# New places for the tasks of a turn, on TensorE, ScalarE and VectorE of an eight-core attention and Fourier kernel

## The chip, the cores and the metric

The kernel runs on the 8 cores of one Trainium2 chip. Each core works on 4 of the 32 images, and the cores share nothing. The metric is the device time in microseconds of the slowest core.

## What is computed

```python
x = x + conv3x3(sign(group_norm(x)), sign(w))        # 32 images, 64 x 64, 32 channels, one group per channel
y = group_norm(x)
x1 = window_attention(y[..., :16])                   # windows of 8 x 8 tokens, 4 heads of 4, a position bias
f = rfft2(y[..., 16:])
amp, pha = abs(f) * amp_w + amp_b, angle(f) * pha_w + pha_b
x2 = abs(irfft2(amp * cos(pha) + 1j * amp * sin(pha)))
out = x + concat(x1, x2) @ proj_w.T + proj_b
```

## The kernel before

Each core runs a software pipeline over its images 0 to 3. A ramp prepares images 0 and 1, then come five calls of `turn(prev, cur, nxt, nx2)` on every engine: (None, 0, 1, 2), (0, 1, 2, 3), (1, 2, 3, None), (2, 3, None, None) and (3, None, None, None). I call them turn 0, 1, 2, 3 and the drain. A turn does the attention of image `cur` in 16 units (`CH` = 16), each with 4 windows of 4 heads in one 128 x 512 tile, and between the units the rest of the work of four images: the output of `prev`, the Fourier part of `cur` and `nxt`, the projection of queries and keys of `nx2` and its convolution and norms.

A unit runs over three engines. TensorE writes scores (`scores`, line 655 for the position bias and 658 for the products) into one of two banks `s_ps`, one unit ahead. VectorE finds the maxima (`find_max`, line 1292) and subtracts them (`less_max`, line 1301). ScalarE takes the exponential (`exps`, line 898). TensorE turns the tile (`turn_probs`, line 666) into the only bank `t_ps`, two units later, ScalarE copies it out (`take_turned`, line 904), and TensorE weighs the values with it (`weigh`, line 677), three units later. So TensorE's turning of a unit waits for ScalarE's copy of the one before. Every fourth unit ends a group: ScalarE's `even_heads` (line 922) and VectorE's `odd_heads` (line 1309).

The tasks, with the lines that the profile names:

- TensorE: `transpose_in` (512), `mean` (519), `conv` (530 and, with the edges, 534), `mean_of_means` (541), `mean_of_squares` (547), `project_qk` (555), `transpose_z` (571), `dft_rows` (581), `dft_cols` (594, 599), `values` (612), `inverse_kx` (633), `inverse_ky` (642), `output_rest` and `output_att` (688 to 699), `warm` (711). They share two banks `A` and one `m_ps`, and `take_bank` makes each wait until the engine that read the bank last is done.
- ScalarE: `take_image` (811), `sign` (819), `take_qk` and `first_part` (829, 839), `take_z` (855), `take_u` (864), `take_cosines` (871), `amplitude` (876), `angle` (881), `sines` (886), `take_x2` (893), `take_values` (914). The square root, the arctangent and the sine each need a table of their own, and the exponential behind them needs its own again: two table loads for each.
- VectorE: `negative_mean` (1164), `edges` (1171, 1172), `residual` (1177, 1179), `gather_stats` (1184), `deviation` (1190 to 1192), `variance` (1197), `normalise` (1208), `blocks` (1235), `take_spectrum` (1247 to 1251), `half_turns` (1257, 1258), `invert` (1264, 1267), `take_p` (1275), `finish` (1285), `add_sums`, `invert_sums`, `divide` (1316 to 1334).
- GpSimd runs its own fixed order and isn't touched: `quotient` and `other_parts`, `phase` (1085 to 1095), `alternating` (1041, 1047), `spectrum` (1102 to 1116), `squares` (1057, 1058), `rstd_of` (1021), `amplitudes` (1066 to 1074). SyncE issues the DMAs: queries and keys go out to DRAM (`spread_rows`) and come back in another layout, as do the tokens (`spread_tokens`).

Every engine works through its own program in order, and engines wait for each other by semaphores alone. The order is written by hand. In each engine's `turn`, `run(list, u, image, task)` puts a task at unit `u` into one of three lists, and does nothing if the image is None. `first` runs ahead of the unit's attention steps, `last` behind all, and `side` between them: on TensorE behind `turn_probs` and ahead of `weigh`, on ScalarE behind `exps` and ahead of `take_turned`, on VectorE behind `odd_heads`, right ahead of `last`. Tasks at the same place run in the order of the `run` lines. `at(first, later, last)` picks by turn: its first value in turn 0, the second in turns 1 and 2, the third in turn 3 and the drain:

```python
def slots(cur):
    return lambda first, later, last: first if cur == 0 else last if cur in (B - 1, None) else later
```

## Time and profile before

| | us |
|---|---|
| median of 3 runs | 249.35 (248.89 to 249.99) |
| the profiled execution | 249.97 |
| span of its slowest core, core 6 | 248.2 |
| spans of the eight cores | 244.3 to 248.2 |
| busy on core 6: TensorE, VectorE, ScalarE, GpSimd | 214.6, 192.9, 159.1, 102.3 |

The profile was taken on all eight cores of one execution, and the page and all timelines are those of core 6. The first maximum of a turn marks its start: turn 0 begins at about 43.6 us, turn 1 at 92.70, turn 2 at 145.73, turn 3 at 189.99 and the drain at 230.0. PE, DVE, ACT and POOL are TensorE, VectorE, ScalarE and GpSimd, and PEld is TensorE's loading of weights. The granted clock is 1.00 at 2.4 GHz and 0.50 at 1.2 GHz.

### The profile page before, as it was taken

What the parts mean: (1) busy time and instruction counts of PE and PEld (TensorE: products, weight loads), DVE (VectorE), ACT (ScalarE), POOL (GpSimd) and SP (SyncE); (2) the same over time, 40 slices, a digit from 0 to 9 for tenths busy, and PEclk for the clock granted to TensorE, in tenths of its full rate; (3) what the DMA queues carried; (4) which work ended last, traced back from release to release, by engine and by line L of the source; (5) the groups of instructions that cost most, each with busy time, mean ns of one, the idle gap of its engine ahead of it and who ended that gap; (6) DMA issues with size and microseconds to landing.
All of it is one profiled execution on the core that took longest, in us unless ns stands there. A gap on an engine that the chain in (4) does not pass through costs nothing.

```text
span 248.2 us, 5721 instructions; the slowest of 8 cores (244.3 to 248.2 us)
## 1 busy us (share of the span) xinstructions
PE 214.6 (86%) x2187; PEld 161.3 (65%) x2187; DVE 192.9 (78%) x367; ACT 159.1 (64%) x287; POOL 102.3 (41%) x164
## 2 busy tenths in 40 slices
PE   5678795975997999999997999889998878999891
PEld 1433473664665888777775778678777756877671
DVE  1054697797578889999958699999788989867962
ACT  2246841678766759985734799846769895956500
POOL 0000054788618343595280256691863280420000
PEclk9999999799899799999997999999999999999997
DMA  4990279976899320301799131205994000003003
GB/s 91 258 289 0 66 188 202 235 119 193 232 216 200 63 36 0 95 36 44 227 219 229 52 42 46 85 4 191 228 218 131 3 0 1 3 0 88 3 0 85
DMA packets 24763, 27.39 MB, mean 110 GB/s; under 512 B 14048, under 2 KB 19552, under 8 KB 24736
## 3 DMA queue, kind: packets, MB, share of 16 engines
q1 hardware_dynamic: 24128, 26.57, 44.3%
q10 hardware_dynamic: 608, 0.46, 0.7%
q8 instruction: 17, 0.28, 0.5%
q14 instruction: 10, 0.08, 0.1%
HBM read 17.85 MB, written 9.18 MB: 109 GB/s over the span
## 4 chain that ended last, share of the span: by engine, by line
PE 48%; DVE 20%; ACT 12%; issue 9%; POOL 1%; DVEq 0%; ACTq 0%; POOLq 0%
PE t_ps L666 8%; PE s_ps L655 7%; PE o_ps L677 5%; DVE smax L1292 4%; PE a_ps L633 4%; PE a_ps L594 3%; PE s_ps L658 3%; PE a_ps L555 3%; DVE prob L1301 3%; ACT probT L904 3%; PE a_ps L699 2%; PE a_ps L581 2%; ACT L898 1%; PE a_ps L690 1%; ACT v_op L914 1%
## 5 line engine op out<-in xcount | busy, mean ns | idle before, releaser
L898 ACT ACTIVATE prob<-prob 128x512 f32<-128x512 f32 x64 | 40.4, 631 | 29.8 <-DVE prob L1301 29.5
L1292 DVE TENSOR_REDUCE smax<-s_ps 128x8 f32<-128x512 f32 x64 | 43.4, 678 | 9.0 <-PE s_ps L658 8.9
L666 PE MATMUL t_ps<-c_ident,prob 128*128 128x128 f32 x256 | 40.7, 283 | 9.5 <-ACT probT L904 9.3
L1301 DVE TENSOR_TENSOR prob<-s_ps,smax 128x512 f32<-128x512 f32 x64 | 44.3, 692 | 2.2
L904 ACT ACTIVATE probT<-t_ps 128x512 f32<-128x512 f32 x64 | 37.7, 590 | 12.4 <-PE t_ps L666 12.0
L655 PE MATMUL s_ps<-c_ident,c_middle 128*128 128x128 f32 x256 | 41.2, 284 | 2.1 <-DMA qk_op<-qk_rows 1.8
L655 PEld LDWEIGHTS s_ps<-c_ident,c_middle 128*128 128x128 f32 x256 | 28.4, 145 | 11.7 <-issue 7.4
L666 PEld LDWEIGHTS t_ps<-c_ident,prob 128*128 128x128 f32 x256 | 27.9, 145 | 12.3 <-issue 6.2
L677 PE MATMUL o_ps<-probT,v_op 128*32 128x128 f32 x512 | 27.5, 287 | 0.3 <-ACT probT L904 0.3
L658 PE MATMUL s_ps<-qk_op 96*128 96x128 bf16 x256 | 25.3, 221 | 0.0
L658 PEld LDWEIGHTS s_ps<-qk_op 96*128 96x128 bf16 x256 | 20.0, 98 | 0.7
L1021 POOL TENSOR_TENSOR rstd<-var_eps,minus_half 128x1 f32<-128x1 f32 x4 | 2.2, 554 | 38.7 <-DVE var_eps L1197 33.8
L677 PEld LDWEIGHTS o_ps<-probT,v_op 128*32 128x32 f32 x512 | 10.4, 109 | 11.1 <-issue 9.2
L711 PE MATMUL s_ps<-ones 128*128 128x512 bf16 x49 | 15.3, 454 | 1.0 <-POOL ones L1149 1.0
L898 ACT ACT_TABLE_LOAD x12 | 15.4, 1283 | 0.2
L1102 POOL TENSOR_TENSOR gre<-amp,sc 128x272 f32<-128x272 f32 x4 | 3.0, 761 | 28.2 <-ACT sc L886 28.2
L1324 DVE RECIPROCAL att_r<-sums_of 128x128 f32<-128x128 f32 x16 | 14.0, 914 | 0.1
L1235 DVE TENSOR_SCALAR qk_blocks<-qk_parts,c_first 128x1024 bf16<-128x1024 bf16 (+2 forms) x30 | 13.7, 509 | 0.0
L1164 DVE TENSOR_REDUCE neg_mean<-m_ps 128x1 f32<-128x2 f32 x4 | 0.6, 156 | 15.0 <-PE m_ps L519 15.0
L555 PE MATMUL a_ps<-xn,c_first 128*32 128x256 f32 x128 | 9.3, 439 | 3.2 <-DVE xn L1208 3.2
L633 PE MATMUL a_ps<-c_last,gop 64*128 64x128 f32 x128 | 11.1, 323 | 0.4 <-DVE out_sb L1285 0.4
L633 PEld LDWEIGHTS a_ps<-c_last,gop 64*128 64x128 f32 x128 | 9.4, 222 | 2.2 <-issue 2.2
(152 smaller groups left out, 421.4 us busy)
## 6 DMA issues: line engine op xcount, KB each, us to landing
qk_op<-qk_rows SPq DMA_DIRECT2D x24, 256.0 KB, 9.1
qk_rows<-qk_blocks SPq DMA_DIRECT2D x9, 512.0 KB, 3.2
qk_op<-qk_rows SPq DMA_DIRECT2D x6, 512.0 KB, 7.8
out<-out_sb SPq DMA_DIRECT2D x8, 256.0 KB, 7.6
xin<-x SPq DMA_DIRECT2D x6, 256.0 KB, 8.2
qk_op<-qk_rows SPq DMA_DIRECT2D x8, 192.0 KB, 5.5
qk_rows<-qk_blocks SPq DMA_DIRECT2D x3, 384.0 KB, 6.4
c_last<-in_last SPq DMA_DIRECT2D x1, 977.0 KB, 12.3
```

The source lines that it names most:

```text
L555: last = mm(o[32 * r:32 * r + 32], w[:, g, :], xn[:, r * 2 * T:(r + 1) * 2 * T, :, :].rearrange("p a s w -> p (a s w)"), start=True, stop= ...
L633: last = mm(A[n][:, q * P:(q + 1) * P], gop[rows, q, 1 - part:3 - part, :], inv[rows, part, :], start=part == 0, stop=part == 1)
L655: mm(o[:, r * P:(r + 1) * P], pos_turned, cs["ident"][:, :], is_transpose=True, start=r == 0, stop=False, skip_group_check=True)
L658: last = mm(o[:, r * P:(r + 1) * P], qs, ks, start=False, stop=r == R - 1, skip_group_check=True)
L666: last = nc.tensor.transpose(t_ps[:, r * P:(r + 1) * P], prob[:, u % RING, r * P:(r + 1) * P], cs["ident"][:, :])
L677: last = mm(o_ps[u // GRP % 2][32 * r:32 * r + 32, (u % GRP) * P:(u % GRP + 1) * P], v_op[:, r, u, :], probT[:, u % 2, r * P:(r + 1) * P], ...
L711: mm(s_ps[bank][:, :], ones[:, :], ones[:, :].unsqueeze(1).to_broadcast([P, 4, P]), start=True, stop=True)
L898: a(prob[:, u % RING, :], prob[:, u % RING, :], ACT.Exp).then_inc(sm["prob_ready"], 1)
L904: a(probT[:, u % 2, :], t_ps[:, :], ACT.Copy).then_inc(sm["probT_ready"], 1)
L1292: st.did(v_.tensor_reduce(smax[:, u % 2, :], seg, AX.X, ALU.max))
L1301: v_.tensor_tensor(prob[:, u % RING, :].rearrange("p (a j) -> p a j", j=TOK), seg, smax[:, b, :].unsqueeze(2).to_broadcast([P, 2 * R, TOK] ...
L1324: st.did(v_.reciprocal(att_r[:, cols], sums_of[:, cols]))
```

## The change

The tasks of a turn get other units and other lists (`first`, `side`, `last`) on TensorE, ScalarE and VectorE. No operation, tile, semaphore or DMA is added, removed or altered, and the attention steps, the ramp and the programs of GpSimd and SyncE stay. `first` and `last` may also differ by turn now, as in `at(first, side, last)`. The whole diff:

```diff
--- before.py
+++ after.py
@@ -749,30 +749,30 @@
                 first, side, last = {}, {}, {}
                 at = slots(cur)
                 run(side, 0, prev, lambda: inverse_ky(prev))
-                run(first, 1, cur, lambda: values(cur, 1))
-                run(last, 1, nxt, lambda: transpose_z(nxt))
-                run(first, at(4, 5, 5), nx2, lambda: transpose_in(nx2))
-                run(side, 5, nxt, lambda: dft_rows(nxt))
-                run(last, 5, nx2, lambda: mean(nx2))
+                run(last, 1, cur, lambda: values(cur, 1))
+                run(first, at(2, 1, 0), nxt, lambda: transpose_z(nxt))
+                run(last, at(4, 3, 3), nx2, lambda: transpose_in(nx2))
+                run(side, at(5, 5, 2), nxt, lambda: dft_rows(nxt))
+                run(at(side, side, last), at(5, 5, 6), nx2, lambda: mean(nx2))
                 if cur is None:
                     run(side, 3, prev, lambda: output_rest(prev, 0))
                     run(side, 3, prev, lambda: output_rest(prev, 1))
-                    run(side, 4, prev, lambda: warm(10))
-                    run(side, 6, prev, lambda: output_att(prev, 0))
-                    run(side, 7, prev, lambda: output_att(prev, 1))
+                    run(at(side, first, first), at(4, 6, 5), prev, lambda: warm(10))
+                    run(at(first, side, first), at(5, 6, 7), prev, lambda: output_att(prev, 0))
+                    run(at(side, first, first), 7, prev, lambda: output_att(prev, 1))
                 else:
-                    run(last, at(6, 6, 8), prev, lambda: output(prev, 0))
-                    run(last, at(7, 7, 8), prev, lambda: output(prev, 1))
-                run(last, at(6, 7, 7), nx2, lambda: conv(nx2, 0))
-                run(last, at(6, 9, 9), nx2, lambda: conv(nx2, 1))
-                run(side, 8, nxt, lambda: dft_cols(nxt, 0))
+                    run(at(last, last, side), at(6, 6, 8), prev, lambda: output(prev, 0))
+                    run(at(first, side, last), at(10, 7, 8), prev, lambda: output(prev, 1))
+                run(at(last, last, side), at(6, 7, 8), nx2, lambda: conv(nx2, 0))
+                run(side, at(7, 9, 9), nx2, lambda: conv(nx2, 1))
+                run(at(side, side, last), 8, nxt, lambda: dft_cols(nxt, 0))
                 run(last, 8, nxt, lambda: dft_cols(nxt, 1))
-                run(last, 10, nx2, lambda: mean_of_means(nx2))
-                run(side, at(11, 11, 12), cur, lambda: inverse_kx(cur, 0))
-                run(last, at(10, 12, 12), nx2, lambda: mean_of_squares(nx2))
-                run(last, at(12, 13, 14), cur, lambda: inverse_kx(cur, 1))
-                run(side, 15, nxt, lambda: values(nxt, 0))
-                run(side, 15, nx2, lambda: project_qk(nx2))
+                run(last, at(10, 10, 11), nx2, lambda: mean_of_means(nx2))
+                run(at(first, last, last), at(11, 12, 14), cur, lambda: inverse_kx(cur, 0))
+                run(at(last, first, first), at(10, 13, 12), nx2, lambda: mean_of_squares(nx2))
+                run(at(last, side, last), at(12, 13, 14), cur, lambda: inverse_kx(cur, 1))
+                run(at(side, first, last), at(13, 15, 15), nxt, lambda: values(nxt, 0))
+                run(at(side, side, first), 15, nx2, lambda: project_qk(nx2))
                 for u in range(CH):
                     for step in first.get(u, []):
                         step()
@@ -949,19 +949,19 @@
             def turn(prev, cur, nxt, nx2):
                 first, side, last = {}, {}, {}
                 at = slots(cur)
-                run(first, at(1, 0, 0), nxt, lambda: take_qk(nxt + 1))
-                run(first, at(1, 0, 0), nxt, lambda: first_part(nxt + 1))
-                run(last, 0, prev, lambda: take_x2(prev))
-                run(side, at(1, 4, 3), cur, lambda: take_values(cur, 1))
+                run(at(first, first, side), at(1, 0, 0), nxt, lambda: take_qk(nxt + 1))
+                run(at(first, first, side), at(1, 0, 0), nxt, lambda: first_part(nxt + 1))
+                run(last, at(2, 0, 1), prev, lambda: take_x2(prev))
+                run(at(last, first, first), at(1, 4, 2), cur, lambda: take_values(cur, 1))
                 run(last, at(2, 0, 0), cur, lambda: angle(cur))
-                run(first, at(1, 2, 2), nxt, lambda: take_z(nxt))
-                run(first, 5, nx2, lambda: take_image(nx2))
-                run(first, 6, nxt, lambda: take_u(nxt))
-                run(first, 6, nx2, lambda: sign(nx2))
-                run(first, 8, cur, lambda: sines(cur))
-                run(first, 9, nxt, lambda: take_cosines(nxt))
-                run(side, at(11, 14, 14), nxt, lambda: amplitude(nxt))
-                run(side, 15, nxt, lambda: take_values(nxt, 0))
+                run(first, at(4, 3, 6), nxt, lambda: take_z(nxt))
+                run(first, at(5, 5, 6), nx2, lambda: take_image(nx2))
+                run(at(first, first, side), 6, nxt, lambda: take_u(nxt))
+                run(at(first, side, side), at(6, 7, 7), nx2, lambda: sign(nx2))
+                run(side, at(7, 9, 9), cur, lambda: sines(cur))
+                run(first, at(9, 9, 8), nxt, lambda: take_cosines(nxt))
+                run(at(last, side, side), at(10, 12, 14), nxt, lambda: amplitude(nxt))
+                run(at(side, last, side), 15, nxt, lambda: take_values(nxt, 0))
                 for u in range(CH):
                     for step in first.get(u, []):
                         step()
@@ -1366,32 +1366,32 @@
             def turn(prev, cur, nxt, nx2):
                 first, side, last = {}, {}, {}
                 at = slots(cur)
-                run(side, 0, cur, lambda: invert(cur, 0))
-                run(last, at(2, 0, 0), cur, lambda: invert(cur, 1))
+                run(at(last, first, first), 0, cur, lambda: invert(cur, 0))
+                run(at(last, first, first), at(1, 0, 0), cur, lambda: invert(cur, 1))
                 run(side, 0, prev, lambda: add_sums(prev, 0))
                 run(last, 0, prev, lambda: invert_sums(prev, 0, 0))
-                run(last, 0, prev, lambda: invert_sums(prev, 0, 1))
-                run(last, 1, prev, lambda: divide(prev, 0))
-                run(side, 4, prev, lambda: add_sums(prev, 1))
+                run(last, at(1, 1, 0), prev, lambda: invert_sums(prev, 0, 1))
+                run(at(first, last, last), at(2, 1, 1), prev, lambda: divide(prev, 0))
+                run(at(last, last, side), at(2, 4, 4), prev, lambda: add_sums(prev, 1))
                 run(last, at(5, 5, 7), prev, lambda: divide(prev, 1))
                 run(side, at(5, 5, 6), prev, lambda: invert_sums(prev, 1, 0))
                 run(side, at(5, 5, 7), prev, lambda: invert_sums(prev, 1, 1))
-                run(first, at(3, 3, 3), nxt, lambda: blocks(nxt + 1, 0))
-                run(side, at(3, 6, 6), nxt, lambda: blocks(nxt + 1, 1))
+                run(first, 3, nxt, lambda: blocks(nxt + 1, 0))
+                run(at(first, side, side), at(3, 6, 6), nxt, lambda: blocks(nxt + 1, 1))
                 run(last, at(3, 6, 6), nxt, lambda: blocks(nxt + 1, 2))
                 run(last, 5, nx2, lambda: negative_mean(nx2))
-                run(side, 6, nx2, lambda: edges(nx2))
-                run(first, at(8, 8, 10), prev, lambda: finish(prev, 0))
-                run(side, at(8, 8, 12), prev, lambda: finish(prev, 1))
-                run(last, 8, nx2, lambda: residual(nx2, 0))
-                run(first, at(9, 10, 10), nx2, lambda: residual(nx2, 1))
+                run(at(side, side, last), at(6, 8, 9), nx2, lambda: edges(nx2))
+                run(at(side, first, first), at(8, 8, 10), prev, lambda: finish(prev, 0))
+                run(at(last, side, side), at(10, 8, 13), prev, lambda: finish(prev, 1))
+                run(side, at(7, 8, 10), nx2, lambda: residual(nx2, 0))
+                run(at(first, side, side), at(9, 10, 10), nx2, lambda: residual(nx2, 1))
                 run(last, at(9, 10, 10), nx2, lambda: gather_stats(nx2))
-                run(last, at(10, 9, 9), nxt, lambda: take_spectrum(nxt))
-                run(last, 10, nx2, lambda: deviation(nx2))
-                run(first, at(13, 11, 11), nxt, lambda: half_turns(nxt))
-                run(side, at(11, 14, 14), nx2, lambda: variance(nx2))
-                run(side, at(13, 14, 15), cur, lambda: take_p(cur, 0))
-                run(last, at(12, 14, 14), nx2, lambda: normalise(nx2))
+                run(last, at(10, 9, 10), nxt, lambda: take_spectrum(nxt))
+                run(last, at(10, 12, 10), nx2, lambda: deviation(nx2))
+                run(at(side, first, first), at(11, 13, 12), nxt, lambda: half_turns(nxt))
+                run(at(side, first, first), at(11, 14, 13), nx2, lambda: variance(nx2))
+                run(at(last, side, side), at(13, 14, 15), cur, lambda: take_p(cur, 0))
+                run(last, at(12, 15, 15), nx2, lambda: normalise(nx2))
                 run(last, at(13, 14, 15), cur, lambda: take_p(cur, 1))
                 for u in range(CH):
                     for step in first.get(u, []):
```

## Rows read from the trace of the kernel before

**Rows 1.** The cores: span and mean granted clock of TensorE.
```profile
core 4: 244.3 us, clock 0.988
...
core 6: 248.2 us, clock 0.967
```

**Rows 2.** Stretches of the five turns: length; PE, PEld, DVE, ACT, POOL busy; clock; DMA.
```profile
43.60:92.70 49.10, 42.22 (x409) 31.95 (x409) 38.73 (x72) 35.59 (x60) 30.05 (x46) 0.90 0.74 163
92.70:145.73 53.03, 50.52 (x546) 39.84 (x549) 46.47 (x89) 37.21 (x70) 25.71 (x40) 0.97 0.41 107
145.73:189.99 44.26, 41.82 (x487) 33.60 (x479) 40.35 (x76) 34.06 (x63) 25.54 (x39) 1.00 0.52 131
189.99:230.00 40.01, 36.09 (x428) 28.69 (x427) 34.18 (x58) 29.92 (x54) 13.08 (x24) 1.00 0.06 15
230.00:248.20 18.20, 12.10 (x130) 9.04 (x126) 11.01 (x24) 3.40 (x7) 0.00 (x0) 0.92 0.12 30
```

**Rows 3.** Timeline of TensorE in turn 0: start, length, [idle before, its releaser].
```profile
54.86 1.09 PE L512 MATMUL a_ps<-c_ident,xin 128*128 128x128 f32 x8
...
59.45 0.63 PE L666 MATMUL t_ps<-c_ident,prob 128*128 128x128 f32 x4 [2.84 <-ACT probT L904]
...
80.76 0.35 PE L547 MATMUL m_ps<-dev,c_first 128*128 128x1 f32 x2 [1.94 <-DVE dev L1192]
```

**Rows 4.** One stretch of turn 1, in the columns of rows 2.
```profile
132.80:136.20 3.40, 3.40 (x29) 2.80 (x31) 3.33 (x8) 1.64 (x4) 0.00 (x0) 0.51 1.04 220
```

**Rows 5.** Timeline of TensorE in turns 1 and 2.
```profile
131.98 0.38 PE L541 MATMUL m_ps<-bn,c_first 128*128 128x1 f32 x2 [1.48 <-DVE bn L1184]
...
134.12 2.08 PE L633 MATMUL a_ps<-c_last,gop 64*128 64x128 f32 x16
...
180.90 1.16 PE L633 MATMUL a_ps<-c_last,gop 64*128 64x128 f32 x16
```

**Rows 6.** Timeline of VectorE in turn 1, edges and second addition.
```profile
116.47 0.45 DVE L1171 COPY edge_signs<-signs 32x1122 bf16<-32x1122 bf16 x1
...
129.07 0.69 DVE L1177 TENSOR_TENSOR x<-a_ps,x 128x512 f32<-128x512 f32 x1 [1.91 <-PE a_ps L534]
```

**Rows 7.** Timeline of VectorE, the deviation in turns 0 and 1.
```profile
79.05 0.73 DVE L1191 TENSOR_TENSOR dev<-bn,mean 128x1 f32<-128x1 f32 x1
79.81 0.80 DVE L1192 SCALAR_TENSOR_TENSOR dev<-dev,bn 128x1 f32<-128x1 f32 x1
...
132.59 0.16 DVE L1191 TENSOR_TENSOR dev<-bn,mean 128x1 f32<-128x1 f32 x1
```

**Rows 8.** Timeline of GpSimd, squares in turn 0; spectrum and squares in turn 2.
```profile
79.84 0.76 POOL L1058 TENSOR_TENSOR ss<-sq 128x272 f32<-128x272 f32 x1
...
174.06 0.76 POOL L1102 TENSOR_TENSOR gre<-amp,sc 128x272 f32<-128x272 f32 x1 [5.24 <-ACT sc L886]
...
180.65 0.76 POOL L1058 TENSOR_TENSOR ss<-sq 128x272 f32<-128x272 f32 x1
```

**Rows 9.** Timeline of ScalarE in turn 2, sines and what follows.
```profile
172.03 1.28 ACT L886 ACT_TABLE_LOAD   x1
173.32 0.66 ACT L886 ACTIVATE sc<-arg 128x544 f32<-128x544 f32 x1
...
175.29 0.63 ACT L898 ACTIVATE prob<-prob 128x512 f32<-128x512 f32 x1
175.83 0.58 ACT L904 ACTIVATE probT<-t_ps 128x512 f32<-128x512 f32 x1
```

**Rows 10.** Timeline of TensorE in turn 2 and at the drain.
```profile
178.75 0.61 PE L666 MATMUL t_ps<-c_ident,prob 128*128 128x128 f32 x4
...
180.36 0.61 PE L666 MATMUL t_ps<-c_ident,prob 128*128 128x128 f32 x4
...
188.65 0.66 PE L655 MATMUL s_ps<-c_ident,c_middle 128*128 128x128 f32 x4 [0.31 <-DMA qk_op<-qk_rows]
...
231.51 0.63 PE L666 MATMUL t_ps<-c_ident,prob 128*128 128x128 f32 x4 [0.42 <-ACT probT L904]
```

## The prediction

> **What bounds the kernel now.** I read the spans of the cores first, then the stretches of the five turns, then TensorE's waits, and last the timelines of the four engines around each wait. The spans [rows 1]: core 6 takes 248.2 us with a mean clock of 0.967, core 4, with the same program, 244.3 us with 0.988. The stretches of core 6 [rows 2], one for each turn: in turn 1 TensorE is busy 50.52 of 53.03 us, in turn 2 41.82 of 44.26, in turn 3 36.09 of 40.01, with VectorE 3.5 to 4 us below it in turns 0 and 1 and 1.5 to 2 in turns 2 and 3. So TensorE sets the pace, and a new order can only give back its idle time (2.5 us in turn 1, 2.4 in turn 2, 3.9 in turn 3, 6.9 in turn 0) and what it loses to the low clock. VectorE is close behind and sets some stretches, such as units 4 to 6 of turns 1 to 3 (sums, reciprocals and blocks), so a gain on TensorE there is lost.
>
> The waits. In turn 0, 2.84 us for the turned tile of unit 1 and 1.94 us for the deviation [rows 3]; in turn 1, 1.48 us for the statistics [rows 5]. After the last one the clock was 0.51 for 3.4 us [rows 4], the lower level of 1.2 GHz: sixteen matmuls of line 633 took 2.08 us there and 1.16 at 2.4 GHz [rows 5]. Core 6 has three such stretches inside the turns, core 4 none, and their spans differ by 3.9 us [rows 1], so one costs about 1.3 us (an estimate, 3.9 / 3).
>
> **Part by part.** The profiled execution took 249.97 us, 1.8 more than its span and 0.6 more than the median of 249.35. The sum is of differences, so I take it off the median.
>
> *Turn 0.* The transposes of image 2 go from ahead of the 2.84 us wait [rows 3] to behind it. That wait hangs on GpSimd's quotient, then the arctangent, then a table load on ScalarE. None of its inputs starts earlier: the second reciprocal moves ahead of one maximum, but GpSimd's queue does the parts of queries and keys first. So the wait stays, and 0.93 us of transposes (their 1.09 less overlap) that lay beside it fall on the path. Something comes back, as the mean is issued ahead of a weighing and the second convolution no longer stands ahead of unit 8's scores. The bounds are +0.9 and 0, and I take +0.2, since TensorE runs without gaps from here to the mean of squares and VectorE, which gains 1.3 us at unit 8, is not late there. The 1.94 us wait: VectorE's subtraction and square took 0.73 and 0.80 us [rows 7] while GpSimd ran its squares [rows 8], against 0.16 for the same subtraction in turn 1 [rows 7]. After the change GpSimd's squares still start when the spectrum is taken, right ahead of the deviation, so I leave the wait as it is. The Trainium skill (SBUF — State Buffer, "Who interferes with whom") says that a VectorE instruction with two SBUF inputs and a GpSimd one that reads SBUF exclude each other for a whole instruction. By that rule the wait can only shrink if the two do not meet; without it the long subtraction would be chance, and the sum lower by what rival B names.
>
> *Turn 1.* Before, VectorE waited 1.91 us for the second convolution at the head of unit 10, ahead of that unit's maximum [rows 6], and so the statistics came late. After, the convolution stands ahead of the weighing, and the addition behind the maximum, which is ready. TensorE gets to the mean of means about when the statistics are done. This takes away 1.5 us of wait, and the low clock behind it, 1.3. The deviation also goes to unit 12 and its matmul to unit 13, with room between them. What is late next: the edges move from unit 6 to side 8, behind VectorE's maximum of unit 8, while the first convolution stays last in unit 7. By the old timeline TensorE has the signs and does three taps, then waits until two copies of 0.45 us [rows 6] end: +0.9 (bounds 0 and 1.5). The normalising goes from unit 14 to the end of unit 15, and the projection waits for it some 0.7 us, but VectorE is then ahead and sets the first six units of turn 2. VectorE's end of turn 1 comes 0.4 us further ahead than TensorE's, and small waits of 0.2 go. Sum: -1.5 - 1.3 + 0.9 - 0.4 - 0.2 = -2.5.
>
> *Turn 2.* The values of the second half are taken ahead of the exponential of unit 4, so that a 1.06 us wait of TensorE goes down; it brings nothing, as VectorE's subtraction of unit 6 is what the scores of unit 8 wait for. Then the sines. ScalarE did them first in unit 8: a load of 1.28, a sine of 0.66 and another load, 3.26 us from 172.03 until the exponential [rows 9], beside two dft matmul groups. Now they come at side 9, behind unit 9's exponential, and TensorE's units 9 to 11 hold nothing else, each 1.61 us [rows 10]. The turned tile of unit 8 is copied only after two loads, a sine, two exponentials (0.54 each with overlap) and the copy of unit 7 (0.58, [rows 9]), at about 180.7 of the old time, where the transposes of unit 9 are due at 180.4: +0.4. The sine also ends 3.6 us later. GpSimd needs 7.4 us from there (174.06 to 181.41, [rows 8]) until the sum of squares is out, which puts it at 185.0, while the amplitude goes from side 14 to side 12. It stands ahead of the copy of unit 10, which ends at 186.0, and the transposes of unit 11 are due at 185.0: +1.0. Behind the waiting amplitude are queued ScalarE's copies and exponentials, and TensorE waits for them. The DMA wait of 0.31 us at unit 15 [rows 10] goes, as the scores come later and values stand ahead. Sum +1.1, bounds 0 (the gaps fall where TensorE waits anyway) and +2.4 (the longer wait costs a stretch of low clock too). The Trainium skill (ScalarE: Activation LUTs, "What ACT_TABLE_LOAD costs") puts 1.38 us of drain on top of each 1.28 us load. The rows show the sine 1.29 us after its load began [rows 9], with none of it; by the page, two switches would make the loss 1.1 + 2.8 = 3.9 us and the whole a slowdown of 1.3. The rows decide.
>
> *Turn 3 and the end.* The sines at side 9 make a wait of 0.4 at unit 9, as in turn 2; the two inverse transforms together at unit 14 no longer wait for the output's last addition. I let these cancel, within 0.4. At the head of the drain the 0.42 us wait [rows 10] goes, and the inverse along ky then waits for VectorE: -0.3. The reciprocals ahead of the first maximum cost VectorE nothing in sum, and the tangent that comes earlier ends in a wait for the even heads that VectorE sets. No DMA is moved in a queue; the loads of image 3 are issued behind the same blocks.
>
> Sum: +0.2 - 2.5 + 1.1 - 0.3 = -1.5 us, 249.35 - 1.5 = 247.8.
>
> **The rivals.**
> A, the forecast: turn 1 gives 2.5, of which turn 2 takes 1.1. 247.8, with 246.6 to 249.0 by its bounds.
> B, the new places fit better than by my timeline: in turn 0 the deviation misses GpSimd's squares (GpSimd's spectrum ends 2 us earlier there), the wait shrinks from 1.94 to about 1.0, and the clock stays up: 0.9 + 1.3 = 2.2 more, 245.6; if the sines don't bind in turn 2 either, 244.5. For it: the 0.16 us subtraction of turn 1. Against: the squares wait for the same spectrum as before.
> C, no change: the wait for the statistics comes back as the wait for the edges and for the normalised image, and the low clock with it. The gain of 2.5 shrinks to about 1.2, which turn 2 takes: 249.2.
> D, slower: ScalarE's sines and amplitude, with units of TensorE beside them that hold no other work, decide. It costs 1.4 in turn 2 as worked out; if the wait also brings the low clock (1.3) and turn 1 has the same two losses (2.7) because its spectrum too ends after unit 12, then 247.8 + 1.3 + 2.7 = 251.8, and 251 with part of it. It decides from the point where the sum of squares comes later than ScalarE's exponential of unit 12 in both turns. Against: in turn 1 the conv and its wait leave ScalarE some 2 us of room.
>
> **How the numbers follow.** A measurement of this kernel can tell about 0.5%, 1.25 us: faster is under 248.1, slower over 250.6. Chances: A 0.46, B 0.27, C 0.15, D 0.12. A lies for two thirds under 248.1 (0.31) and for one third within (0.15). Faster: 0.31 + 0.27 = 0.58. Same: 0.15 + 0.15 = 0.30, slower 0.12. The range runs from between the two ends of B, 245.0, to 250.2, which leaves out the deep end of B and D.
>
> **What would show it.** In the profile after: in turn 1 TensorE's wait for the statistics (line 541) gone and no low clock near units 11 and 12; the wait for the edges (line 534) at 0.5 to 1.2 us in turn 1; the 1.94 us for the deviation in turn 0 still there; in turn 2 a new wait of 0.5 to 1.5 us of the transposes of line 666 at units 9 to 11, with the amplitude waiting for GpSimd's sum. Turn 1 should be 2 to 3 us shorter from the first maximum to the next turn's, turn 2 about 1 longer. I am wrong if turn 2 is not longer (B), or if turn 1 is not shorter (C, D).

## The result and the profile after

The changed kernel took 253.28 us (252.97 to 254.19, 4 runs), the kernel before 249.67 (248.89 to 252.5, 4 runs). The ratio is 1.0117, with an interval of 1.0077 to 1.0156 (the medians alone give 1.0145): slower by 1.2%, outside my range of 245.0 to 250.2.

First the spans of the cores. Five of the eight are longer than before and three, cores 1, 3 and 6, a little shorter; their median is 248.7 us against 247.1. The mean clock is lower on seven of the eight:

```profile
core 0: 250.9 us, clock 0.936
...
core 5: 251.5 us, clock 0.936
core 6: 246.5 us, clock 0.958
```

Then the same five stretches of the slowest core, 5, cut at the first maximum of each turn; columns as in [rows 2]:

```profile
45.30:99.09 53.79, 47.14 (x454) 35.72 (x454) 42.62 (x74) 37.80 (x66) 30.35 (x46) 0.84 0.68 143
99.09:149.15 50.06, 47.40 (x534) 37.24 (x526) 46.63 (x89) 38.07 (x70) 26.42 (x40) 1.00 0.43 113
149.15:194.84 45.69, 42.62 (x486) 34.55 (x479) 40.38 (x75) 34.26 (x62) 25.77 (x39) 1.00 0.50 127
194.84:235.00 40.16, 36.58 (x418) 28.65 (x417) 33.46 (x60) 28.26 (x50) 12.02 (x22) 0.96 0.06 15
```

Turn 0 is 4.7 us longer with a clock of 0.84, not 0.90; turn 1 is 3.0 shorter at the full clock; turn 2 is 1.4 longer; turn 3 now has a clock of 0.96. These cuts hide something, though. The reciprocals of `invert` now run ahead of a turn's first maximum from turn 1 on, which pushes that mark back. So I also cut at the maximum of unit 1 (line 1292), behind the reciprocals in both kernels, and took the median of the eight cores:

| median of 8 cores, us | turn 0, first maximum to unit 1 of turn 1 | to unit 1 of turn 2 | to unit 1 of turn 3 | to unit 15 of turn 3 | to VectorE's end |
|---|---|---|---|---|---|
| before | 53.3 | 53.1 | 44.3 | 32.5 | 15.4 |
| changed | 55.7 | 50.1 | 46.5 | 32.1 | 16.3 |
| difference | +2.4 | -3.0 | +2.3 | -0.4 | +0.9 |

These differences sum to +2.1 (rounded); the slowest core's span grew by 3.3, since its turn 0 is the worst of the eight. One mark is still not clean. One 0.9 us reciprocal of the sums (`invert_sums`, line 1324) went from ahead of maximum 1 to behind it in turns 1 and 2, not in turn 3. So 0.9 of turn 2's +2.3 belongs to turn 0: truly about +3.3 there, -3.0, and +1.4 in turn 2. At unit 15 of turn 0, which has no such shift, the changed kernel is 3.2 behind (48.7 us from the first maximum against 45.5).

**Turn 1** is as forecast. The timeline of TensorE shows line 541 with no wait, where [rows 5] had 1.48, and a new wait for the edges:

```profile
125.80 0.84 PE L534 MATMUL a_ps<-edge_signs,conv_w 128*128 128x512 bf16 x3 [0.82 <-DVE edge_signs L1172]
...
135.06 0.38 PE L541 MATMUL m_ps<-bn,c_first 128*128 128x1 f32 x2
...
138.50 1.16 PE L633 MATMUL a_ps<-c_last,gop 64*128 64x128 f32 x16
```

The inverse transform of line 633 takes 1.16 us here, which is 2.4 GHz; it took 2.08 in [rows 5].

**Turn 0** on the same core, TensorE and then ScalarE:

```profile
58.98 1.12 PE L655 MATMUL s_ps<-c_ident,c_middle 128*128 128x128 f32 x4 [2.99 <-DVE prob L1301]
...
61.24 1.09 PE L666 MATMUL t_ps<-c_ident,prob 128*128 128x128 f32 x4 [0.72 <-ACT probT L904]
...
62.84 1.97 PE L512 MATMUL a_ps<-c_ident,xin 128*128 128x128 f32 x8
64.60 1.06 PE L655 MATMUL s_ps<-c_ident,c_middle 128*128 128x128 f32 x4
```

```profile
54.67 1.28 ACT L881 ACT_TABLE_LOAD   x1
58.24 0.43 ACT L881 ACTIVATE atn<-rec 128x272 f32<-128x272 f32 x1 [2.29 <-POOL rec L1080]
58.69 1.28 ACT L898 ACT_TABLE_LOAD   x1
59.98 0.63 ACT L898 ACTIVATE prob<-prob 128x512 f32<-128x512 f32 x1
60.52 0.58 ACT L904 ACTIVATE probT<-t_ps 128x512 f32<-128x512 f32 x1
61.00 0.65 ACT L855 ACTIVATE zs<-a_ps 128x256 f32<-128x256 f32 x2
```

The transposes of image 2 took 1.97 us behind the wait, at the lower clock, where they had taken 1.09 ahead of it [rows 3]. On all eight cores they take 1.97 here; before, four cores had 1.09, three 1.41 to 1.47 and one 1.97. The second group shows what I had not followed: `take_z` (line 855) now comes behind the arctangent, its wait for GpSimd's quotient and two table loads. Its copies end at 61.65, and the transposes begin at 62.84 without a wait for them, so in this kernel the late copies hold nothing up there. The wait for the deviation is 1.79 us, on all eight cores:

```profile
83.15 0.56 PE L547 MATMUL m_ps<-dev,c_first 128*128 128x1 f32 x2 [1.79 <-DVE dev L1192]
```

**Turn 2**: the waits that I had worked out are there, 0.43 and 0.86 us on TensorE, and the amplitude waits for the sum of squares on ScalarE:

```profile
182.49 0.63 PE L666 MATMUL t_ps<-c_ident,prob 128*128 128x128 f32 x4 [0.43 <-ACT probT L904]
...
187.85 0.63 PE L666 MATMUL t_ps<-c_ident,prob 128*128 128x128 f32 x4 [0.86 <-ACT probT L904]
```

```profile
177.38 1.28 ACT L886 ACT_TABLE_LOAD   x1
178.67 0.66 ACT L886 ACTIVATE sc<-arg 128x544 f32<-128x544 f32 x1
...
186.79 0.43 ACT L876 ACTIVATE amp<-ss 128x272 f32<-128x272 f32 x1 [0.28 <-POOL ss L1058]
```

**Turn 3 and the end**: waits on TensorE around units 2 to 5, and one stretch of 32 matmuls ahead of the last transposes:

```profile
201.79 0.63 PE L666 MATMUL t_ps<-c_ident,prob 128*128 128x128 f32 x4 [0.81 <-ACT probT L904]
...
203.37 0.66 PE L655 MATMUL s_ps<-c_ident,c_middle 128*128 128x128 f32 x4 [0.59 <-DVE prob L1301]
...
205.44 0.83 PE L666 MATMUL t_ps<-c_ident,prob 128*128 128x128 f32 x4 [1.20 <-ACT probT L904]
...
231.41 2.06 PE L633 MATMUL a_ps<-c_last,gop 64*128 64x128 f32 x32
```

### The profile page after: what moved, and what is told of

Its sections match the earlier page's. It is cut to its first block, busy times and chain, and to the rows that moved or that the text cites. A ratio compares the mean times of both kernels' runs of the same rounds, so it can differ in the third digit from the quotient of the medians.

```text
span 251.5 us, 5721 instructions; the slowest of 8 cores (245.9 to 251.5 us)
## 1 busy us (share of the span) xinstructions
PE 217.8 (87%) x2187; PEld 162.9 (65%) x2187; DVE 194.9 (77%) x367; ACT 159.6 (63%) x287; POOL 102.6 (41%) x164
## 4 chain that ended last, share of the span: by engine, by line
PE 46%; DVE 16%; ACT 13%; issue 8%; POOL 6%; DVEq 0%; ACTq 0%; POOLq 0%
PE t_ps L666 9%; PE s_ps L655 7%; PE o_ps L677 4%; DVE smax L1292 4%; ACT probT L904 3%; PE a_ps L633 3%; PE s_ps L658 3%; DVE prob L1301 3%; PE a_ps L594 3%; PE a_ps L555 2%; ACT prob L898 2%; PE a_ps L699 2%; PE a_ps L690 2%; ACT L898 2%; PE s_ps L711 2%
## 5 line engine op out<-in xcount | busy, mean ns | idle before, releaser
L655 PE MATMUL s_ps<-c_ident,c_middle 128*128 128x128 f32 x256 | 43.5, 295 | 5.2 <-DVE prob L1301 4.1
L1301 DVE TENSOR_TENSOR prob<-s_ps,smax 128x512 f32<-128x512 f32 x64 | 44.3, 692 | 2.2
L655 PEld LDWEIGHTS s_ps<-c_ident,c_middle 128*128 128x128 f32 x256 | 29.5, 150 | 15.7 <-issue 8.3
L658 PEld LDWEIGHTS s_ps<-qk_op 96*128 96x128 bf16 x256 | 20.8, 101 | 1.0
L711 PE MATMUL s_ps<-ones 128*128 128x512 bf16 x49 | 15.4, 454 | 1.0 <-POOL ones L1149 1.0
L898 ACT ACT_TABLE_LOAD x12 | 15.4, 1283 | 0.2
L1235 DVE TENSOR_SCALAR qk_blocks<-qk_parts,c_first 128x1024 bf16<-128x1024 bf16 (+2 forms) x30 | 15.0, 554 | 0.0
L1324 DVE RECIPROCAL att_r<-sums_of 128x128 f32<-128x128 f32 x16 | 14.5, 931 | 0.2
L1309 DVE SCALAR_TENSOR_TENSOR att_u<-o_ps,c_middle,att_even 128x256 f32<-128x256 f32 x16 | 7.7, 480 | 4.4 <-ACT att_even L922 4.2
L633 PE MATMUL a_ps<-c_last,gop 64*128 64x128 f32 x128 | 9.9, 302 | 0.0
```

Source lines behind the costliest of these rows:

```text
L633: last = mm(A[n][:, q * P:(q + 1) * P], gop[rows, q, 1 - part:3 - part, :], inv[rows, part, :], start=part == 0, stop=part == 1)
L655: mm(o[:, r * P:(r + 1) * P], pos_turned, cs["ident"][:, :], is_transpose=True, start=r == 0, stop=False, skip_group_check=True)
L658: last = mm(o[:, r * P:(r + 1) * P], qs, ks, start=False, stop=r == R - 1, skip_group_check=True)
L711: mm(s_ps[bank][:, :], ones[:, :], ones[:, :].unsqueeze(1).to_broadcast([P, 4, P]), start=True, stop=True)
L898: a(prob[:, u % RING, :], prob[:, u % RING, :], ACT.Exp).then_inc(sm["prob_ready"], 1)
L1235: v_.tensor_scalar(qk_blocks[:, part, first:end, b, :], qk_parts[:, part % 2, columns(n)].rearrange("p (u i) -> p u i", i=TOK), cs["blocks ...
```

## The experiments

All compute the whole result. "Ratio" is against the kernel before, run beside each; "unit 6" is the time from turn 0's first maximum to its maximum of unit 6 (before 19.7, changed 21.9), and all stretches are medians of eight cores, cut as in the table. The diffs are against the kernel that each text names.

**1 and 2. Which turn.** Turn 0's old places in the changed kernel (every `at(...)` gets before's first value), and before with the new places of turns 1 and 2 alone (the second value), as in

```diff
-    run(last, at(4, 3, 3), nx2, lambda: transpose_in(nx2))
+    run(at(first, last, last), at(4, 3, 3), nx2, lambda: transpose_in(nx2))
```

> The changed kernel with the places of turn 0 put back (first value of every at), turns 1 to 3 and the drain as changed. Theory: turn 0 is the step that failed; from its first maximum to the second maximum of turn 1 the cores go from 55.7 us (median) back to 53.3, turn 1 stays at 50.1, turn 2 at 46.5, and the ratio to the kernel before is 0.995 to 1.003. Rival (the loss lies in turn 2 and the drain, turn 0 is only the clock's chance): turn 0 stays at 55 or more and the ratio at 1.01.

> The kernel before with the new places in turns 1 and 2 alone. Theory: the parts add up, turn 1 goes from 53.1 to 50.1 and turn 2 from 44.3 to 46.5, so the whole is 0.7 us shorter, ratio 0.997 (0.993 to 1.001). Rival (turn 1 is only short because turn 0 handed it a later start, or turn 2 long because of turn 1): one of the two lengths goes back towards that of before by over 1 us.

The first: ratio 0.9993 [0.9961, 1.0025], turn 0 52.8 us. Turn 0's places cost 2.9. The second: 0.9935 [0.9905, 0.9964], turns 50.4, 46.9 and 31.2, end 15.4. Together they price turn 3 and the drain too: from unit 1 of turn 3 on, the first needs 48.9 us and the second, with before's places there, 46.7.

**3. The blocks alone.** VectorE's second part of the blocks at `first` 3 of turn 0 in the kernel before.

```diff
-    run(side, at(3, 6, 6), nxt, lambda: blocks(nxt + 1, 1))
+    run(at(first, side, side), at(3, 6, 6), nxt, lambda: blocks(nxt + 1, 1))
```

> The kernel before with one move: in turn 0 the blocks of the second part go ahead of unit 3's maximum. Theory A (this move makes turn 0 long: VectorE sits behind GpSimd's subtraction, the scores of unit 5 wait for unit 3's subtraction, TensorE idles early and its clock falls for longer): the third maximum comes some 3 us later, TensorE waits about 3 us for line 1301, and turn 0 is 1 to 2.4 us longer, ratio 1.004 to 1.01. Theory B (the transposes behind the wait, or the moves of units 11 to 15, make it long): turn 0 within 0.5 us of 53.3 and ratio 1.000.

Ratio 1.0006 [0.9968, 1.0044]. Unit 3's maximum came 2.1 us late (11.4 against 9.4), but unit 6 stood at 20.0 and the turn took 53.7. My theory fell: that delay is taken up.

**4. The sines.** Experiment 1's kernel with the sines at `first` 8 and the amplitude at `side` 14 in turns 1 and 2.

```diff
-    run(at(first, side, side), at(8, 9, 9), cur, lambda: sines(cur))
+    run(at(first, first, side), at(8, 8, 9), cur, lambda: sines(cur))
-    run(side, at(11, 12, 14), nxt, lambda: amplitude(nxt))
+    run(side, at(11, 14, 14), nxt, lambda: amplitude(nxt))
```

> The first of these kernels (turn 0 as before) with two of ScalarE's tasks of turns 1 and 2 put back: the sines to the head of unit 8, the amplitude to unit 14. Theory: ScalarE's late sines and early amplitude are what made turn 2 longer; turn 2 goes from 46.5 to 44.3 to 44.8, turn 1 stays at 50.1 to 50.6, and the ratio is 0.985 to 0.992. Rival (turn 2 is longer by its matmuls' new places): turn 2 stays over 46 and the ratio near that of the first.

Ratio 0.992 [0.9882, 0.9958]; turn 2 went from 46.5 to 45.4, a gain of 1.1 and not the 1.7 to 2.2 expected. The rest of the excess is the shifted mark of 0.9.

**5 to 7. Which part of turn 0.** On experiment 1's kernel: turn 0's new places of units 0 to 5; of those only the transposes; and the new places of units 6 to 15.

> The places of before in turn 0, except those of its units 0 to 5, which are the changed kernel's (transposes of image 2, their copies and mean, values and inverses a unit apart, the blocks at side 3); turns 1 to 3 as in the changed kernel. From the first maximum of turn 0, unit 6 stands at 19.7 us with the old places and at 21.9 with the new. Theory A (the first third of turn 0 carries the loss at unit 6, and all of it lasts): unit 6 at 21.5 to 22, the turn 55 us long, 252.5 us in all, ratio to before 1.008. Theory B (the loss of unit 6 is taken up again by slack, and the later places carry what lasts): unit 6 at 21.9 but the turn under 53.5 us, 250.5 us. Theory C (only both together are slow): both under 53.5 here and in its sister run.

> As the run above, but of turn 0 only the transposes of image 2 are at last 4, behind the wait for VectorE, where the changed kernel has them; all else of turn 0 has the places of before. My prediction gave this move 0 to 0.9 us. Theory A (the transposes alone, as they fall into the low clock, hold up TensorE and through the image's mean all of unit 5 to 6): unit 6 at 21 us or more against 19.7, the turn 54 us or more. Theory B (they cost what they take at the low clock and no more): unit 6 at 20.2 to 20.8, the turn 53.3 to 53.7 us. Nothing at all (they hide): unit 6 at 19.7, turn 52.8 us.

> The sister run: of turn 0 the units 6 to 15 have the changed kernel's places (inverse_kx of the same turn at first 11, conv at side 7, sines at side 7, amplitude at last 10, values at side 13), units 0 to 5 those of before; turns 1 to 3 as in the changed kernel. With old places unit 12 stands at 37.2 us from the first maximum, with all new ones at 41.4. Theory A (only the first third matters, and what follows it is only carried along): unit 12 at 37.2 to 37.8, the turn 52.8 to 53.3 us. Theory B (inverse_kx put ahead of the scores of unit 12 costs about 2 us of its own): unit 12 at 39 to 39.5; it lasts if the turn is 55 us long, and is given back if it is under 53.5.

Units 0 to 5: unit 6 at 21.5, turn 54.7, ratio 1.0041 [1.0011, 1.0072]. The transposes alone: unit 6 at 22.6, turn 54.6, but a ratio of 0.9992 [0.995, 1.0034], which does not confirm what its profile shows; the median of its runs, 252.11, was next to the former's 252.17, and 1.2 us over the 250.9 of the kernel before beside it. TensorE waits with nothing left beside the wait, and the transposes follow it (core 7, where the same wait in experiment 1 is 0.84 us):

```profile
59.33 1.08 PE L666 MATMUL t_ps<-c_ident,prob 128*128 128x128 f32 x4 [3.74 <-ACT probT L904]
...
60.93 1.97 PE L512 MATMUL a_ps<-c_ident,xin 128*128 128x128 f32 x8
```

Units 6 to 15: unit 12 at 37.8, turn 51.9, ratio 0.9965 [0.9932, 0.9999]; they are not the loss. So theory A, by the profiles: the first third carries most of the loss, and `inverse_kx` at `first` 11 has no 2 us of its own.

**8. Turns 1 and 2 with the sines left.** Experiment 2's kernel with sines and amplitude as before.

> Before's turn 0, turn 3 and drain; the changed kernel's places in turns 1 and 2 alone, but with the sines at first 8 and the amplitude at side 14 there, as before. If the parts add up: the run with new places in turns 1 and 2 stood 1.4 to 1.6 us under before, and these two tasks put back were worth 1.1 to 1.5 us in turn 2, so 247.4 to 248.0 us against 250.4 of before, ratio 0.988 to 0.991. If the gain of the sines was only a shift of where turn 2's end marker falls: the ratio stays at 0.9935.

Ratio 0.9885 [0.9842, 0.9928], 248.6 us: the parts add up.

**9, 13 and 15. The pair.** The changed kernel with the transposes put back, and then with `take_z` too; and experiment 1's kernel with `take_z` late alone.

```diff
-    run(last, at(4, 3, 3), nx2, lambda: transpose_in(nx2))
+    run(at(first, last, last), at(4, 3, 3), nx2, lambda: transpose_in(nx2))
-    run(first, at(4, 3, 6), nxt, lambda: take_z(nxt))
+    run(first, at(1, 3, 6), nxt, lambda: take_z(nxt))
```

> The changed kernel whole, with one task put back: in turn 0 the transposes of image 2 stand at first 4 again, ahead of TensorE's wait for the probabilities, not at last 4 behind it. The changed kernel's unit 6 stands 21.9 us after the first maximum, its turn is 55.7 us long. Theory A (the transposes behind the wait are the dear move: 1.97 us at the low clock on the path, with unit 5 held back): unit 6 at 19.7 to 20.3, the turn 52.5 to 53.5 us, ratio to before 1.000 to 1.005. Theory B (the blocks of VectorE or another move of the first units cost as much, and the time goes only when both are undone): unit 6 at 21 or more, the turn 54.5 us or more, ratio 1.008 to 1.012.

> The changed kernel whole, with two tasks of turn 0 put back: the transposes of image 2 at first 4 on TensorE, and the copies of z on ScalarE at first 1 (the changed kernel has them at first 4, behind the arctangent and its two table loads). With the transposes alone put back, they waited 1.22 us for those copies and unit 6 stood at 23.05 us from the first maximum, against 21.9 in the changed kernel and 19.7 with all old places. Theory A (the two moves hang together: the copies of z behind the arctangent force the transposes behind the wait, and that pair makes the loss of the first third): unit 6 at 19.9 to 20.5, the turn 53 to 53.8 us against 55.7, ratio to before 0.998 to 1.003. Theory B (the blocks of VectorE, put ahead of maximum 3, or the second values make it): unit 6 at 21.5 or more, the turn 55 us or more, ratio 1.005 or more.

> Before's places in turn 0 but for one: the copies of z on ScalarE at first 4 (before: first 1), the transposes of image 2 left at first 4 on TensorE; turns 1 to 3 as in the changed kernel. Theory A (the copies of z behind the arctangent hold up the transposes, which want the bank that the copies free, and with them the scores of unit 4 or 5): a wait of 1 us or more of the transposes for the copies of z, and unit 6 at 21.5 to 23 us against 19.7, turn 0 54.5 us or more against 52.8. Theory B (the copies are free there): no such wait, unit 6 at 19.7 to 20.2, turn 0 53 us.

The transposes alone put back: unit 6 later still, at 23.05, turn 55.1, ratio 1.0015 [0.9986, 1.0044]. By the places that is theory B, and my theory A fell; the ratio is lower than B had, though. Part of that is the other side of the ratio: the kernel before had a median of 251.62 us beside this one and of 249.67 beside the changed kernel. The two kernels' own medians, 252.13 and 253.28, are 1.15 apart, and turn 0 of the profiles gives 0.6 of it; the changed kernel was not run again beside these, so the rest stays open. TensorE's timeline on core 7 tells why unit 6 is late, and it is not the blocks:

```profile
60.15 1.94 PE L512 MATMUL a_ps<-c_ident,xin 128*128 128x128 f32 x8 [1.22 <-ACT zs L855]
61.89 1.06 PE L655 MATMUL s_ps<-c_ident,c_middle 128*128 128x128 f32 x4
```

They want the bank that `take_z` frees, and stand in front of the next scores while they wait. With `take_z` late alone (core 7), the same:

```profile
55.06 1.11 PE L655 MATMUL s_ps<-c_ident,c_middle 128*128 128x128 f32 x4 [3.24 <-DMA qk_op<-qk_rows]
...
59.86 1.94 PE L512 MATMUL a_ps<-c_ident,xin 128*128 128x128 f32 x8 [1.81 <-ACT zs L855]
```

All eight cores have such a wait, 1.8 to 5.7 us here and 1.2 to 5.2 in experiment 9. Unit 6 at 22.9, turn 55.8, ratio 1.0069 [1.0043, 1.0096]: this one move, with the transposes left in their old place, has the size of the whole loss of turn 0. With both put back, unit 6 at 20.3, turn 53.9, ratio 1.0003 [0.9978, 1.0028], and no core's transposes wait for the copies. They run in 1.09 us at the full clock on core 7 (five cores have 1.09 to 1.18, three 1.91 to 1.97):

```profile
51.83 0.65 PE L655 MATMUL s_ps<-c_ident,c_middle 128*128 128x128 f32 x4 [1.59 <-DMA qk_op<-qk_rows]
...
53.44 1.09 PE L512 MATMUL a_ps<-c_ident,xin 128*128 128x128 f32 x8
55.94 0.66 PE L655 MATMUL s_ps<-c_ident,c_middle 128*128 128x128 f32 x4 [1.41 <-DVE prob L1301]
...
58.21 0.63 PE L666 MATMUL t_ps<-c_ident,prob 128*128 128x128 f32 x4 [1.39 <-ACT probT L904]
```

**11 and 12. Turn 3.** Experiment 8's kernel with one pair of places of turn 3 more, and with one:

```diff
-    run(at(first, last, first), 1, cur, lambda: values(cur, 1))
+    run(at(first, last, last), 1, cur, lambda: values(cur, 1))
-    run(at(side, first, side), at(1, 4, 3), cur, lambda: take_values(cur, 1))
+    run(at(side, first, first), at(1, 4, 2), cur, lambda: take_values(cur, 1))
```

```diff
-    run(at(side, last, side), at(11, 12, 12), cur, lambda: inverse_kx(cur, 0))
+    run(at(side, last, last), at(11, 12, 14), cur, lambda: inverse_kx(cur, 0))
```

> The best of the runs so far (new places in turns 1 and 2 but for sines and amplitude, before's elsewhere) with one move more, in turn 3: the second values on TensorE at last 1 and their copy on ScalarE at first 2, as in the changed kernel. The prediction had turn 3 and the end at -0.3 us; the changed kernel's turn 3 has unit 6 some 1.4 us later against unit 1 than before's. Theory A (these two tasks bring the wait for the copies on ScalarE, and the clock falls at it): units 3 to 6 of turn 3 take 7.1 us or more against 5.7, a stretch of low clock at about 200 us on most cores, turn 3 0.5 to 1.4 us longer. Theory B (another task of turn 3, as the sums or the output, makes it): 5.7 us still, turn 3 within 0.3 us of 31.75.

> The same best run with one other move more, in turn 3: the first inverse transform (inverse_kx of image 0) from side 12 to last 14, where the changed kernel has it, so that both of them stand in one stretch of 32 matmuls (2.06 us) ahead of unit 15's transposes. Theory A (the end is 0.86 us longer in the changed kernel for this alone): from the last maximum to the end 16.3 us against 15.44, and the stretch before it up to 0.5 us shorter, so 0.4 to 0.9 us in all. Theory B (the placement of the drain's own tasks makes it): the end stays at 15.44 us.

The values: units 3 to 6 took 7.2 us against 5.7 (in the kernel before, 7.1), turn 3 33.1 against 31.75, the end the same, and seven cores of eight had a stretch at 1.2 GHz near 200 us; the one without it took 6.3 us for these units. Ratio 0.9881 [0.9825, 0.9937], where its base had 0.9885: the medians of the profile show a loss of 1.4 us, the timed runs do not resolve it. The inverse: turn 3 30.2 against 31.75, end 16.6 against 15.4, so 0.4 less in all. Theory A had the place right (the end grows by this task alone) and the sum wrong, as the stretch before shrinks by more; ratio 0.9825 [0.9768, 0.9882].

**10 and 14. The good parts together.** The new places of units 6 to 15 of turn 0 in experiment 8's kernel, and then the late inverse of turn 3 as well.

> The new places where they gained and the old ones where they lost: units 6 to 15 of turn 0 new (its sister run had a turn 0 of 51.9 us against 52.8), turns 1 and 2 new but for sines and amplitude, turn 3 and the drain as before. If the parts add up: turn 0 51.9 to 52.3, turn 1 50.1 to 50.5, turn 2 45.3, turn 3 31.8, end 15.4; ratio 0.983 to 0.987, 247 us where before has 250.5. If the later part of turn 0 gained only by chance of the low clock: as the run with new places in turns 1 and 2 alone, ratio 0.9885.

> The new places of units 6 to 15 of turn 0, of turns 1 and 2 but for sines and amplitude, and of the first inverse transform of turn 3 (last 14); before's elsewhere. If the parts add up: turn 3 30.2 and end 16.6, as in the run with that transform, turn 1 50.1, turn 2 45.3; by the profiles 0.4 to 0.8 us under each of its two sister runs, ratio 0.980 to 0.985. If the later part of turn 0 is worth nothing: as the run with the late inverse alone, 0.9825 in its own interval.

The first: 0.9865 [0.981, 0.992], turn 0 53.7, so the later part of turn 0 gave nothing on top. The second is the fastest by median, 246.23 us (246.07 to 246.98) beside 250.65, ratio 0.9827 [0.9788, 0.9866], about 2.9% under the changed kernel if the two ratios are compared, and no different from the late inverse alone.

## Why the prediction was wrong

- **Turn 0, +0.2: this step failed, and it is the miss.** It measured +2.9, by experiment 1. Two terms of it were wrong. I put the transposes at 0.93 us behind the wait, +0.9 at most, and took +0.2 with what comes back. They took 1.97 there in the changed kernel, and this move alone makes turn 0 1.8 us longer by the profile of experiment 6, which its timed runs do not resolve. And I put `take_z` at nothing without a reason: its move from unit 1 to unit 4 of ScalarE looks like three units and is an arctangent, a wait for GpSimd and two table loads. With the transposes in their old place it costs 3.0 us (experiment 15), as they wait for the bank that it frees.
- **The two do not add up.** In the changed kernel the transposes stand behind the copies anyway, and experiment 5, with both moves late, has a turn 0 of 54.7 us where experiment 6, with one, has 54.6. Either alone loses the time, and only both put back (experiment 13) recover 1.9 of the 2.9 us. The last 1.0 I did not settle. The new places of units 6 to 15 gave 0.9 back in experiment 7, but the changed kernel, which has them on top of experiment 5's, is 1.0 longer than that.
- **The clock.** In the changed kernel's profile a core spent on average 14.5 us of turn 0 at 1.2 GHz, in that of experiment 1 9.8, before 8.5 (twice the part of the clock that is missing, times the length of each stretch). Across the eight cores of the 17 kernels profiled, each compared with the mean of its kernel, a microsecond there went with a turn 0 longer by 0.32 us (correlation 0.76). At that slope the 4.7 us more than in experiment 1 stand for 1.5 of the 2.9. This is an estimate from an association: no run changed the clock alone, and the waits that go with it cost time of their own. Rival D had the clock as a price, but in turns 1 and 2; it fell in turns 0 and 3.
- **Turn 1, -2.5: right, -3.0 measured.** The wait of line 541 and the low clock went, and the edges' wait is 0.82 where I had 0.9.
- **Turn 2, +1.1: right in kind and nearly in size.** It is +1.4 with the mark corrected, and the two waits are 0.43 and 0.86 where I had 0.4 and 1.0. Experiment 4 gives 1.1 of it back.
- **Turn 3 and the end, -0.3: the sign was wrong.** It is +0.5 against before, and some 2 us against what before's places give behind the new turn 2 (experiments 1 and 2). "I let these cancel" covered the sines and the inverse; the latter is indeed a small gain of 0.4. The move of the second values, to `last` 1 on TensorE and unit 2 of ScalarE, which I did not cost, is a loss of 1.4 by the profile of experiment 11, by a wait and the clock behind it. It is one against what before's places would give there: in the kernel before these units took 7.1 us too.
- **The deviation in turn 0: right in kind.** The wait is 1.79 us where it was 1.94, so rival B's wait of about 1.0 did not come.
- **Range and chances.** Each bound came from one wait at one clock. A range that held two more low stretches for a core (2 times 1.3 by the prediction's own estimate) would have reached 252.8, still short of 253.3. By the slope above a stretch of 3.4 us costs 1.1, not 1.3. My signs of being wrong looked at the lengths of turns 1 and 2 alone. Both came out as forecast, and the time did not: no sign watched the length of turn 0, which I had changed as well.

## What to carry to other kernels

A task's place must be priced by what its engine does between the old and the new place, table loads and waits for others among it, and then by who needs the buffer that it frees: of a list of moves, those that looked smallest made the loss. Work that fills a wait of TensorE costs little there, even at the lower clock: in experiment 1 seven of eight cores ran the transposes ahead of unit 4 in 1.71 to 1.97 us, and turn 0 was still 52.8 us. Behind the wait it costs its length, and in the changed kernel that was the length at the lower clock on every core. Moves that share a bank are undone together: one alone put unit 6 at 23.05 us, later than the 21.9 with both moved (experiment 9).

## What the runs showed of the hardware

Idle stretches in turn 0 went with the lower clock. In the changed kernel (core 5) TensorE had been idle for 2.99 us when the first of these stretches began, and the second begins within its wait of 1.79 us for the deviation; columns as in [rows 2]:

```profile
59.00:65.80 6.80, 6.08 (x36) 5.00 (x37) 4.27 (x6) 5.39 (x12) 6.15 (x10) 0.50 0.88 257
82.90:89.70 6.80, 6.55 (x45) 5.50 (x46) 4.72 (x11) 3.93 (x6) 4.17 (x8) 0.50 0.15 30
```

With `take_z` late alone (core 7), and with both moves put back (core 7), the same 10 us:

```profile
54.00:64.20 10.20, 7.32 (x48) 5.98 (x48) 6.47 (x9) 4.83 (x9) 9.01 (x12) 0.50 0.64 150
```

```profile
54.00:64.20 10.20, 7.13 (x76) 5.45 (x75) 7.72 (x13) 8.01 (x17) 8.85 (x14) 1.00 0.79 237
```

TensorE is busy about as long in both, but at 1.2 GHz it gets 48 matmuls done, and at 2.4 GHz 76 (of several sizes). The level is not the moves' alone. On core 7 TensorE had waited 3.24 us for the DMA of queries and keys (`qk_op`), until 55.06, with `take_z` late, and 1.59, until 51.83, with both back. This wait varies from core to core in every kernel, from none to 4.4 us, and neither move concerns it. The two waits of about 1.4 us with both back left the clock at 1.00.

VectorE's small subtraction for the deviation took 0.16 us in turn 1 before [rows 7]. In the changed kernel GpSimd's squares moved under it in turn 1 (core 5, VectorE and then GpSimd), and it took 0.56. The instruction behind it took 0.22 there (first line) and 0.80 here:

```profile
132.79 0.22 DVE L1192 SCALAR_TENSOR_TENSOR dev<-dev,bn 128x1 f32<-128x1 f32 x1
```

```profile
137.96 0.56 DVE L1191 TENSOR_TENSOR dev<-bn,mean 128x1 f32<-128x1 f32 x1
138.55 0.80 DVE L1192 SCALAR_TENSOR_TENSOR dev<-dev,bn 128x1 f32<-128x1 f32 x1
```

```profile
137.41 1.09 POOL L1057 TENSOR_TENSOR sq<-ri 128x544 f32<-128x544 f32 x1
138.58 0.76 POOL L1058 TENSOR_TENSOR ss<-sq 128x272 f32<-128x272 f32 x1
```

The first ends as the first square ends, 138.50, and the second as the second square does. The Trainium skill (SBUF — State Buffer, "Who interferes with whom") states this exclusion, and the trace agrees, with 0.56 against 0.16 us for the same instruction. In the second pair VectorE's record begins first, 138.55 against 138.58, so the rows show that the two end together and not which held up the other. For table loads, the sine of turn 2 began 1.29 us after its load of 1.28; the 1.38 us of drain that the Trainium skill (ScalarE: Activation LUTs, "What ACT_TABLE_LOAD costs") adds is not in the rows.
